# Moving a third of the layer 1 gate/up casts, the scaling of the tail's probabilities, and the input loads of pass 5

### Which function is being tuned?

```python
def _L0_attn_ref(x, Wq, Wk, Wv):      # causal softmax(q k^T / 32) v, T = 2048, C = 1024
    ...
def _L0_ffn_ref(x, w_gate, w_up, w_down):   # int32 weights * 1/127; layer 1 has its own
    h = jax.nn.silu(gate) * up              # hidden 3072
    return jnp.einsum('bsh,dh->bsd', h, wd)
def _L1_attn_ref(x, ...):
    A = jnp.einsum('bshd,bjhd,bkhd->bshjk', Q, K_win, Kp_win) / jnp.sqrt(jnp.float32(D))
    mask = (j_idx > s_idx + (W1 - S)) | (k_idx > s_idx + (W2 - S))
    ...
    Z = jnp.einsum('bshjk,bjhd,bkhd->bshd', P, V_win, Vp_win)
    out = Z.reshape(B, S, OUT) @ W_O + x    # then a layer norm with gamma, beta

x = L0_attn_x                               # [16, 2048, 1024]
x = x + _layernorm(_L0_attn_ref(_layernorm(x), ...))
x = x + _layernorm(_L0_ffn_ref(_layernorm(x), ...))
x = x + _layernorm(_L1_attn_ref(_layernorm(x), ...))
x = x + _layernorm(_L1_ffn_ref(_layernorm(x), ...))
```

### What was edited?

- GpSimd: of the twelve layer 1 raw casts, eight stay in the attention (odd `n` under 16) and four go to the end of the down phases of passes 0 and 1, two to each. The five attention weights of layer 1 are cast at `n` = 3, 8, 13, 18, 23, which was 5, 11, 17, 23, 29.
- VectorE, pass 4: the tail slot that scales the probabilities (the fifth of each six) is taken ahead of the step's gate product; the tail's value products (`products`) go one slot later, behind it.
- SyncE, pass 4: the wait for the tail's result, its store, the constants and the four residual loads go from the end of gate/up to the down phase, behind the eight input loads of pass 5; the residual loads stand ahead of the store and the constants.

```diff
             def gate_up_plain(B):
                 for i in range(48):
                     n, hc, half = 48 * PLAIN[B] + i, i // 2, i % 2
+                    early = scaled_upto(B, i)
+                    for _ in range(tail_slots(i - 1), early):
+                        next(tail)
                     dv.wait_ge(S["silu"], n + 1)
                     dv.wait_ge(S["up"], n + 1)
                     dv.scalar_tensor_tensor(...
                                             ).then_inc(S["pair_free"], 1)
-                    tail_pieces(B, i)
+                    if B == TAIL_PASS:
+                        for _ in range(early, tail_slots(i)):
+                            next(tail)
                     chunk_sums(B, hc, half)
+
+            def scaled_upto(B, i):
+
+                done = tail_slots(i - 1)
+                if B == TAIL_PASS:
+                    for slot in range(done, tail_slots(i)):
+                        if 13 <= slot < 61 and (slot - 13) % 6 == 4:
+                            return slot + 1
+                return done
...
                     dv.wait_ge(S["t_p"], bt + 1)
+                    yield
                     if bt < 7:
                         products(bt + 1)
-                    yield
                     yield
...
                     if n < 24 and n % 2 == 0:
                         cast_raw(0, n // 2)
-                    if n % 6 == 5:
-                        po.dma_start(out=s_l1w[n // 6][:, :], in_=l1w[n // 6][:, :], max_dma_last_dim=4096
+                    if n % 5 == 3 and n < 25:
+                        po.dma_start(out=s_l1w[n // 5][:, :], in_=l1w[n // 5][:, :], max_dma_last_dim=4096
                                      ).then_inc(S["cast_w"], 16)
-                    if n < 24 and n % 2:
+                    if n < 16 and n % 2:
                         cast_raw(1, n // 2)
...
+                    if B < 2 and j > 5:
+                        cast_raw(1, 8 + 2 * B + j - 6)
...
-                if B == TAIL_PASS:
-                    sp.wait_ge(S["t_out"], 1)
-                    sp.dma_start(out=tres[:, :], in_=TX).then_inc(S["tres_st"], 16)
-                    sp.wait_ge(S["tres_st"], 16)
-                    chain_constants()
-                    for jj in range(4):
-                        rx_load(B, jj)
...
                     for q in range(8):
                         xp_load(B + 1, q)
+                if B == TAIL_PASS:
+                    sp.wait_ge(S["t_out"], 1)
+                    for jj in range(4):
+                        rx_load(B, jj)
+                    sp.dma_start(out=tres[:, :], in_=TX).then_inc(S["tres_st"], 16)
+                    sp.wait_ge(S["tres_st"], 16)
+                    chain_constants()
```

More of the change, by code:

```diff
@@ L969, in chain_step @@
                 normal(keys, 0 if k < len(chain) else 1)
-            def tail_pieces(B, i):
-                if B == TAIL_PASS:
-                    for _ in range(tail_slots(i - 1), tail_slots(i)):
-                        next(tail)
             def gate_up(B):
```

### Where does the old version spend its time?

One profiled execution on the slowest core, in us unless ns is written; L12 is line 12 of the kernel. 1 busy time (PEld: TensorE's weight loads), 2 busy tenths in 40 slices (PEclk: granted clock), 3 DMA queues, 4 the chain that ended last, 5 costly groups with the idle time before them and its releaser, 6 DMA issues.

```text
span 2680.8 us, 40399 instructions; the slowest of 8 cores (2663.2 to 2680.8 us)
## 1 busy us (share of the span) xinstructions
PE 2493.9 (93%) x12461; PEld 1167.4 (44%) x12704; DVE 1464.5 (55%) x3409; ACT 881.7 (33%) x1230; POOL 1012.3 (38%) x686
## 2 busy tenths in 40 slices
PE   5889998879999999999999998889899999999998
PEld 2334443434444444444444443444344444444443
DVE  3144344424446675767667665654667667664443
ACT  2333233322112253245325332443234315422320
POOL 0121122101002575567457620210457556744432
PEclk9989999989999999999999999999899999999999
DMA  9399999945984465446446655943546535633432
GB/s 191 45 185 169 154 169 176 169 120 125 237 224 161 167 199 189 148 163 199 155 161 199 211 166 191 215 136 103 194 147 208 197 136 188 214 143 126 152 115 79
DMA packets 129586, 443.97 MB, mean 166 GB/s; under 512 B 11904, under 2 KB 18048, under 8 KB 129376
## 3 DMA queue, kind: packets, MB, share of 16 engines
q1 hardware_dynamic: 99648, 386.84, 43.2%
q0 software_dynamic: 29728, 54.53, 16.7%
HBM read 397.03 MB, written 134.48 MB: 198 GB/s over the span
## 4 chain that ended last, share of the span: by engine, by line
PE 76%; DMA 8%; DVE 7%; issue 4%; ACT 3%; POOL 1%; SPq 1%; DVEq 0%; another core or an unknown queue 0%; ACTq 0%; POOLq 0%
PE PS L490 29%; PE PS L573 22%; PE PS L525 10%; PE PS L389 3%; PE PS L434 3%; DMA A<-x_in 3%; PE PS L410 3%; PE PS L377 2%; DMA A<-xa 2%; PE PS L367 1%; PE PS L456 1%; DVE BNS L766 1%; DMA s_gu<-A 1%; DMA A<-s_gu 1%; DVE BNS L763 1%
## 5 line engine op out<-in xcount | busy, mean ns | idle before, releaser
L490 PE MATMUL PS<-A 128*128 128x512 bf16 x3948 | 876.1, 380 | 22.3 <-DVE A L981 12.2
L573 PE MATMUL PS<-A 128*128 128x512 bf16 x3009 | 664.6, 379 | 3.7 <-issue 0.5
L490 PEld LDWEIGHTS PS<-A 128*128 128x128 bf16 x4032 | 393.9, 98 | 502.6 <-issue 37.3
L573 PEld LDWEIGHTS PS<-A 128*128 128x128 bf16 x3072 | 299.6, 98 | 357.0 <-issue 2.4
L1470 POOL TENSOR_TENSOR A<-A 128x1024 f32<-128x1024 f32 x64 | 150.4, 2351 | 543.3 <-DVE A L1017 543.3
L525 PE MATMUL PS<-A 128*128 128x512 bf16 x1496 | 335.4, 379 | 3.5 <-issue 1.6
L1412 POOL TENSOR_TENSOR A<-A 128x512 bf16<-128x512 f32 x144 | 183.0, 1271 | 291.5 <-DVE A L938 291.5
L1141 ACT ACTIVATE A<-PS 128x512 bf16<-128x512 f32 (+5 forms) x246 | 174.9, 726 | 335.4 <-PE PS L377 128.6
L1401 POOL TENSOR_TENSOR A<-A 128x1024 f32<-128x1024 f32 x32 | 75.2, 2350 | 539.8 <-ACT A L1184 539.8
L525 PEld LDWEIGHTS PS<-A 128*128 128x128 bf16 x1536 | 147.5, 98 | 177.9 <-issue 6.8
L981 DVE SCALAR_TENSOR_TENSOR A<-PS,A 128x512 f32<-128x512 f32 x144 | 99.6, 691 | 183.8 <-PE PS L490 145.3
(11 more groups left out here) (121 smaller groups left out, 2614.2 us busy)
## 6 DMA issues: line engine op xcount, KB each, us to landing
A<-s_gu SPq DMA_DIRECT2D x144, 896.0 KB, 5.7
A<-x_in SPq DMA_DIRECT2D x64, 512.0 KB, 18.5
A<-xa SPq DMA_DIRECT2D x64, 512.0 KB, 7.1
A<-xc SPq DMA_DIRECT2D x64, 512.0 KB, 7.0
s_gu<-A SPq DMA_DIRECT2D x48, 640.0 KB, 4.7
s_gu<-gu POOLq DMA_DIRECT2D x48, 512.0 KB, 60.4
A<-s_gu SPq DMA_DIRECT2D x96, 256.0 KB, 6.4
xa<-A SPq DMA_DIRECT2D x32, 512.0 KB, 13.4
```

Of the source, the lines that this page charges most:

```text
L490: ins = pe.matmul(b, A[:, w + cc * 128:w + (cc + 1) * 128], A[:, x + cc * 512:x + (cc + 1) * 512], start=(fresh and cc == 0), stop=(cc == ...
L573: ins = pe.matmul(b, A[:, H0 + hc * 1024 + t * 128: H0 + hc * 1024 + (t + 1) * 128], A[:, WD0 + hc * 1024 + dh * 512: WD0 + hc * 1024 + (d ...
```

### How fast was the old version?

| | before |
|---|---|
| time, median of 3 runs | 2682.68 us (2680.99 to 3077.95) |
| the profiled execution: time, span of its slowest core | 2682.36 us, 2680.8 us |
| mean granted TensorE clock, cores | 0.978 to 0.981 |
| busy: TensorE, VectorE, ScalarE, GpSimd | 93%, 55%, 33%, 38% |
| GpSimd's queue: moved, share of 16 DMA engines | 54.53 MB, 16.7% |
| SyncE's queue: moved, share of 16 DMA engines | 386.84 MB, 43.2% |
| chain that ended last: TensorE, DMA, VectorE | 76%, 8%, 7% |

### Did it help?

Change in run time: -0.52%.

The changed kernel takes 0.9948 of the time before, with a 95% interval of 0.9938 to 0.9959: about 14 us faster, where 31 us were forecast. Applied to the 2682.68 us before, that is 2668.7 us: inside the forecast range of 2624 to 2676 us, but less than half of the forecast gain. The comparison leaves out executions in which one die ran at a lower clock; the medians over all executions, 2688.74 us before and 2672.26 us after, hold some of them. In the two profiled executions the slowest core's span goes from 2680.8 to 2673.7 us, and the mean of the eight cores' spans from 2672.6 to 2656.3 us.

A forecast was written before the change was run, and what follows sets the result against it. TensorE, busy for 93% of the span, was taken to bound the kernel, leaving only waits and lower clock to win back. Terms of -13, -10, -8, -3 and +3 us sum to -31 us: 2652 us, range 2624 to 2676.

The forecast's parts named there:

- the wrong step: End of the first two down phases: four added casts, two 512 KB transfers each, where next-pass weight chunks start loading, +3 us.
- the strongest way to a slower kernel: Earlier weight casts hold up the first sequence's loads, moved casts starve two passes' first chunks: 2700 us; no own chance given.
- a quarter of the idle time and lost clock: Attention, 400 to 600 us: four casts leave the second sequence, winning back a quarter of 54 us, -13 us.
- The backlog that the prediction expected: Attention, second sequence's start: weight casts drawn forward make it larger than before; about half the difference left by its end.
- Scaling the probabilities ahead of the gate product: Tail, pass 4: TensorE's eight waits for VectorE's scaling, 11.9 us together, nearly go; gate product has two banks of slack, -10 us.
- The input loads ahead of the wait for the tail: Pass 5's inputs: load starts about 2.5 us sooner and lands sooner, -8 us, and -3 us of the clock.

### Why was the prediction wrong by half, and where it was right?

**The main cause of the outcome.** The kernel is 0.52% faster, about 14 us, because pass 4 gives back 20 us and the attention 10, and the start of the gate/up phases of passes 1 and 2 takes 14 of these 30 (stage times in the mean of the eight cores, which leave 16 us; the 14 us are by the slowest core). That loss was the wrong step. The prediction counted +3 us for the four layer 1 raw casts that the change moves to the end of the first two down phases; they cost 14. Each of the two gate/up phases became 7 us longer (147.4 to 154.4 and 147.1 to 154.0 us). The prediction saw that weight chunks of the next pass start to load there. It even named, as the strongest way to a slower kernel, that these casts starve the first chunks of two passes, but in its sum it gave them 3 us. They did starve them.

**What happens there.** The second cast of each down phase, two transfers, is issued behind the last row tile's sum, when TensorE is already in the next gate/up (911 us, against its start at 903). The DMA engines are then 0.95 busy, and a weight chunk that otherwise lands in 4.5 us takes 12.3 (11.0 to 13.9 us on the eight cores). The kernel holds three chunks, which the first products use up; TensorE waits 4.0 and 4.8 us for the next in the two passes of the slowest core, and in pass 1 its granted clock is 0.81 to 0.85 from 910 to 940 us, where it was 1.00 on the slowest core before. In the mean of the eight cores the wait for chunks in pass 1 rose from 0.2 to 4.3 us, and the time that the lower clock takes, by its records, from 0.9 to 4.5 us: the wait is about half of the loss, the clock the other half. In pass 2 the wait rose from 0.2 to 6.0 us and the clock's part from 0.9 to 3.4, so there the wait is the larger part. The Trainium skill ("DMA: Bandwidth & Descriptors", "Issuing engines are not separate DMA queues") says that transfers issued by different engines run on the same 16 DMA engines and interleave; the trace agrees, with SyncE's chunk at 12.3 us for 4.5 while GpSimd's casts are under way.

**How it was shown.** With only the position of the four casts changed, to behind the second and third row tile of the same down phases, the gate/up phases are back at 147.8 and 146.7 us, the down phases are no longer than before, and the kernel takes 0.9905 of the time before (0.987 to 0.994). With all casts put back where they were and the two other parts of the change kept, the kernel takes 0.993 of the time before, in two executions, and the gate/up phases are at 147.5 and 146.8 us. With the new cast schedule alone it takes 1.0011 (0.9995 to 1.0027): no gain by itself.

**The attention: net size near by luck, its two parts unsized.** The prediction counted -13 us, a quarter of the idle time and lost clock that it saw there, by a guess that the weight casts drawn forward leave about half of what taking four raw casts out relieves. It put no figure on either part. Measured is -9.6 us. With the weight casts put back to their old steps and the four raw casts still out, the attention takes 622.2 us in the mean of the cores of one execution, 27 us less than the 649.4 before (25 less than with all casts at their old places on the same chip). So drawing the weights forward costs 14 to 18 us of that relief, more than half. The backlog that the prediction expected at the second sequence's start is there: with the change, steps 8 to 24 of the attention come 4 to 8 us later than before, and the steps from 28 on are earlier, by 9.6. The last weight cast is a part of the cost: before, it ran at 616 us, when the DMA engines were about half idle; the change issues it at 478 us, it lands at 554 (slowest cores), and the row loads beside it take 14.8 us (median) where they take 6.0 without it. But of the 17.5 us between the changed kernel and the one with the weight casts put back, 7.9 are there before this cast is issued, so the earlier casts cost too; how much is its own is not shown.

**Pass 4: right in its outcome, with one step mis-sized.** Scaling the probabilities ahead of the gate product was forecast at -10 us. TensorE's wait for it falls from 11.9 us in eight waits to 2.3 in one, and the gate/up phase from 249.7 to 239.7 us; the later gate product held nothing up. The input loads ahead of the wait for the tail were forecast at -11 us with the clock. The prediction had the load start about 2.5 us sooner, by the two constants and four residual tiles no longer ahead of it. It starts 4.9 us sooner (8.5 us for 13.4 behind the tail's last product, slowest cores): the store of the tail's result, which SyncE waited for before the constants, is out of the way as well. The load lands in 4.9 us for 12.2, TensorE's wait falls from 11.9 to 1.9 us, the clock of that stretch goes from 0.86 to 1.00, and the down phase takes 87.9 us for 98.0. These two parts were not run apart from each other; each is read from the stage and the wait that it acts on.

**Not settled.** In the slowest core of the profiled executions the attention hardly shortened (651.8 to 651.0 us) although the mean fell by 9.6. Why the cores scatter over 20 us there with the change, and over 11 without it, is open. The two repairs, the casts earlier in the down phases and the weight casts at their old steps, were not run together.

### What carries over to other kernels?

The price of a background transfer depends on the load that it meets: the same four casts cost 14 us at the end of the down phases and nothing that the stage times show some 50 us earlier. So place it by asking which load is issued in the time it takes, and how much prefetch stands between that load and TensorE. Where the DMA engines are full, taking work out pays less when other work is drawn into the gap: the relief of four casts was worth 25 to 27 us alone, and 10 with the weight casts drawn forward. And a wait of TensorE can cost more than its length: with 4.1 us more of waiting in pass 1 came 3.6 us of lower clock, with 5.8 us in pass 2 came 2.5.

### What did the runs show of the hardware that was not expected?

With casting transfers under way (512 KB written each, memory to memory, from int32 to bf16), the 16 DMA engines were busy to a share of 0.88 to 0.98 while only 132 to 157 GB/s moved; plain loads reached 359 GB/s at 1.00 (850 to 870 us and the stretch from 880 us of the kernel with the casts earlier). The profile counts what a cast writes, four transfers as 2.10 MB, and a cast reads twice that, as int32 is twice as wide as bf16. Beside them a load of 896 KB issued by SyncE took 12.3 us for 4.5.

A wait of 2.3 us was enough for the clock to fall, though not each time. At the start of pass 1 each core waits 2.3 us for the same step of VectorE in both kernels. By the clock's records the granted clock fell to its lower level, 1.2 GHz, behind that wait for 3.4 us in four of eight cores before and in seven of eight with the change. With the chunk wait of the changed kernel, 2.8 to 5.6 us, it fell for 3.4 to 6.8 us in all eight; before, where that wait is 1.5 us at most, in none.
